# Reordering the rounds of two edge passes: gathers, one-hots, copies and parts take other places

**Trace summary.** How to read it: one execution, slowest core, us unless ns; L and a number is a source line. 1 busy time by engine, 2 the same in 40 slices (tenths; PEclk the granted TensorE clock), 3 DMA queues, 4 the chain that set the end, 5 groups by cost and what they waited for, 6 DMA issues and landing times. The chain is left out here.

```text
span 9578.8 us, 175193 instructions
## 1 busy us (share of the span) xinstructions
PE 5938.6 (62%) x41118; PEld 4548.2 (47%) x41119; DVE 4784.9 (50%) x14686; ACT 1635.8 (17%) x4790; POOL 3177.5 (33%) x3830
## 2 busy tenths in 40 slices
PE   2222214388888888787566666666666666665776
PEld 2222212277777777772444444443445444443222
DVE  7343335877767754446545454444443444444233
ACT  2000000011111111110222222211222222221000
POOL 2888870077777754440122222210111111110000
PEclk9999999998888865558566666676655566665887
DMA  1111113066666689984344333352221212221875
GB/s 40 25 27 27 24 29 56 12 147 141 137 136 139 137 104 92 95 99 157 79 95 95 95 95 95 95 189 80 57 57 56 57 56 56 57 56 44 342 292 209
DMA packets 901799, 928.93 MB, mean 97 GB/s; under 512 B 156112, under 2 KB 822800, under 8 KB 901303
## 3 DMA queue, kind: packets, MB, share of 16 engines
q1 hardware_dynamic: 614162, 778.23, 26.7%
q0 software_dynamic: 73216, 51.39, 10.5%
q10 hardware_dynamic: 214352, 98.41, 3.6%
HBM read 641.69 MB, written 284.95 MB: 97 GB/s over the span
## 5 line engine op out<-in xcount | busy, mean ns | idle before, releaser
L454 POOL DMA_INDIRECT WK<-y_d,WK x1488 | 1458.6, 980 | 465.0 <-issue 433.5
L461 POOL TENSOR_TENSOR WK<-WK 128x256 bf16<-128x256 f32 x744 | 515.8, 693 | 2432.7 <-ACT WK L1309 2432.7
L435 POOL DMA_INDIRECT slots<-small x800 | 997.5, 1247 | 239.1 <-issue 239.1
L1484 PE MATMUL ps<-WK 128*128 128x128 f32 x2976 | 789.9, 356 | 409.0 <-DVE WK L849 245.7
L849 DVE SCALAR_TENSOR_TENSOR WK<-WK,ps 128x256 f32<-128x256 f32 x1488 | 707.5, 475 | 384.1 <-DMA A_ds<-WK 224.3
L1408 PE MATMUL ps<-WK 25*125 25x25 f32 x1600 | 343.6, 381 | 859.5 <-DVE WK L704 859.5
L1621 PE MATMUL ps<-WK 128*128 128x64 bf16 x4464 | 407.1, 228 | 680.2 <-POOL WK L461 680.2
L1484 PEld LDWEIGHTS ps<-WK 128*128 128x128 f32 x2976 | 585.3, 244 | 496.9 <-DVE WK L849 446.1
L1689 PE MATMUL ps<-WK 128*128 128x64 bf16 x4464 | 447.9, 222 | 552.3 <-POOL WK L461 521.1
L1257 ACT ACTIVATE WK<-WK 128x64 f32<-128x64 f32 x1488 | 395.8, 336 | 2288.3 <-DMA WK<-y_d,WK 1596.8
L1408 PEld LDWEIGHTS ps<-WK 25*125 25x125 f32 x1600 | 338.8, 326 | 864.3 <-DVE WK L704 434.1
(11 more groups left out here) (334 smaller groups left out, 13361.3 us busy)
## 6 DMA issues: line engine op xcount, KB each, us to landing
WK<-dlrow_d SPq DMA_DIRECT2D x1116, 128.0 KB, 3.1
WK<-A_sd SPq DMA_DIRECT2D x125, 832.0 KB, 7.8
WK<-A_sd SPq DMA_DIRECT2D x125, 768.0 KB, 7.7
A_ds<-WK ACTq DMA_DIRECT2D x1488, 64.0 KB
A_sd<-WK SPq DMA_DIRECT2D x1488, 64.0 KB
h_d<-WK SPq DMA_DIRECT2D x372, 192.0 KB, 1.9
WK<-h_d SPq DMA_DIRECT2D x372, 192.0 KB, 3.1
WK<-slrow_d SPq DMA_DIRECT2D x372, 128.0 KB, 3.4
```

The source lines that it names most:

```text
L435: nc.gpsimd.indirect_dma_start(out=slots, out_offset=bass.IndirectOffsetOnAxis(ap=idx[:, b, k:k + 1], axis=0), in_=rec[:, b, k, :], in_off ...
L454: nc.gpsimd.indirect_dma_start(out=l_y[:, slot, k, :], out_offset=None, in_=table, in_offset=bass.IndirectOffsetOnAxis(ap=l_idx[:, slot, k ...
L461: nc.gpsimd.tensor_tensor(part(s4, 2), e_r[:, s4 % 2, :].rearrange("p (k d) -> p k d", d=D), part(s4, 1), ALU.subtract).then_inc(S(p + "_l ...
L1484: nc.tensor.matmul(ps[:, 5 + j, at:at + P], b_oS[:, b % 2, e], b_oD[:, s4, e], start=True, stop=True)
```

**Timings so far.**

- time, median of 3 runs: 9601.37 us (9596.07 to 9607.28)
- the profiled execution's own time: 9580.53 us
- its span: 9578.8 us
- TensorE matmul busy: 5938.6 us (62%)
- VectorE busy: 4784.9 us (50%)
- GpSimd busy: 3177.5 us (33%)
- ScalarE busy: 1635.8 us (17%)

**Reference program.**

```python
f = x[rows_src]
dsum = jax.ops.segment_sum(f, rows_dom, num_segments=n)
h = jnp.concatenate([f, dsum[rows_dom]], axis=-1) @ W_unite + b_unite
h = jax.nn.relu(_bn(h, g1, be1))
s = jax.ops.segment_sum(h, rows_dom, num_segments=n)
msg = jax.ops.segment_sum(s[src_e], dst_e, num_segments=n)
h2 = jnp.concatenate([h, msg[rows_dom]], axis=-1) @ W_gconv + b_gconv
h2 = jax.nn.relu(_bn(h2, g2, be2))
agg = jax.ops.segment_sum(h2, rows_src, num_segments=n)
```

**Modification.** In pass b TensorE issues the gather of tile n ahead of the scatter of tile n-3; before, the scatter came first. ScalarE starts its round with the copy of the scattered sum and then copies the first term, ahead of the high part. VectorE makes all one-hots of the gather at the start of its round and those of the scatter between the two sums, and GpSimd makes the low part ahead of its addition. In pass d VectorE makes both kinds of one-hots first, the sums work on tile n-1 in place of n-2 and the rest on n-2 in place of n-3; ScalarE copies the first term ahead of the turned rows, and its high and middle parts move one tile closer as well. TensorE's order in pass d stays.

```diff
@@ -462,15 +462,15 @@
                                         part(s4, 1), ALU.subtract).then_inc(S(p + "_lo"), 1)
 
             def round_b(i, b):
+                v, v4, _ = stage_of(i, b, 2)
+                if v is not None:
+                    low_part("b", v, v4)
                 w, w4, _ = stage_of(i, b, 4)
                 if w is not None:
                     col = bass.ds(dst_of(pool, w) * D, D)
                     pool.wait_ge(S("b_cp"), w + 1)
                     wait_count(pool, S("b_add"), w)
                     nc.gpsimd.tensor_tensor(NT_[2][:, col], NT_[2][:, col], e_a[:, w4 % 2, :], ALU.add).then_inc(S("b_add"), 1)
-                v, v4, _ = stage_of(i, b, 2)
-                if v is not None:
-                    low_part("b", v, v4)
             after(pool, "PQp")
             long_rounds(pool, round_b, 4)
 
@@ -1059,41 +1059,44 @@
                 n, s4, i4 = stage_of(i, b, 0)
                 u, u4, _ = stage_of(i, b, 1)
                 v, v4, _ = stage_of(i, b, 2)
-                if u is not None:
-                    dve.wait_ge(S("b_c"), u + 1)
-                    V.tensor_tensor(z_view(e_t), z_view(e_c[:, u4 % 2]), z_of("b", u4, 1), ALU.add).then_inc(S("b_t"), 1)
                 if n is not None:
                     dve.wait_ge(S(f"b_row{b % 2}"), (2 * i + b // 2 + 1) * 32)
                     wait_count(dve, S("b_z"), n - 1)
                     V.tensor_scalar(e_oST[:, b % 2, :], e_srow[:, b % 2, :], pcol[:], None, ALU.is_equal)
+                    V.tensor_scalar(e_oDT[:, b % 2, :], e_drow[:, b % 2, :], pcol[:], None, ALU.is_equal).then_inc(S("b_tr"), 1)
+                if u is not None:
+                    dve.wait_ge(S("b_c"), u + 1)
+                    wait_count(dve, S("b_s"), u)
+                    V.tensor_tensor(z_view(e_t), z_view(e_c[:, u4 % 2]), z_of("b", u4, 1), ALU.add).then_inc(S("b_t"), 1)
+                if n is not None:
+                    wait_count(dve, S("b_sc"), n - 3)
+                    scatter_onehots(dlf, n, s4).then_inc(S("b_o"), 1)
                 if u is not None:
                     dve.wait_ge(S("b_t"), u + 1)
                     wait_count(dve, S("b_hi"), u - 1)
                     V.tensor_tensor(z_view(e_s[:, u4 % 2, :].rearrange("p (k d) -> p k d", d=D)), z_view(e_t), z_of("b", u4, 2), ALU.add).then_inc(S("b_s"), 1)
-                if n is not None:
-                    V.tensor_scalar(e_oDT[:, b % 2, :], e_drow[:, b % 2, :], pcol[:], None, ALU.is_equal).then_inc(S("b_tr"), 1)
                 if v is not None:
                     dve.wait_ge(S("b_hi"), v + 1)
                     wait_count(dve, S("b_lo"), v - 1)
                     V.scalar_tensor_tensor(out=e_r[:, v4 % 2, :].rearrange("p (k d) -> p k d", d=D), in0=e_s[:, v4 % 2, :].rearrange("p (k d) -> p k d", d=D),
                                            scalar=0.0, in1=part(v4, 0), op0=ALU.max, op1=ALU.subtract).then_inc(S("b_r"), 1)
-                if n is not None:
-                    wait_count(dve, S("b_sc"), n - 3)
-                    scatter_onehots(dlf, n, s4).then_inc(S("b_o"), 1)
             dve.wait_ge(S("pr_mm"), PH)
             long_rounds(dve, round_b, 2)
 
             def round_d(i, b):
                 n, s4, i4 = stage_of(i, b, 0)
-                u, u4, _ = stage_of(i, b, 2)
-                v, v4, _ = stage_of(i, b, 3)
-                if u is not None:
-                    dve.wait_ge(S("d_c"), u + 1)
-                    V.tensor_tensor(z_view(e_t), z_view(e_c[:, u4 % 2]), z_of("d", u4, 1), ALU.add).then_inc(S("d_t"), 1)
+                u, u4, _ = stage_of(i, b, 1)
+                v, v4, _ = stage_of(i, b, 2)
                 if n is not None:
                     dve.wait_ge(S(f"d_row{b % 2}"), (2 * i + b // 2 + 1) * 16)
                     wait_count(dve, S("d_z"), n - 1)
                     V.tensor_scalar(e_oDT[:, b % 2, :], e_drow[:, b % 2, :], pcol[:], None, ALU.is_equal).then_inc(S("d_tr"), 1)
+                    wait_count(dve, S("d_sc"), n - 3)
+                    scatter_onehots(slf, n, s4).then_inc(S("d_o"), 1)
+                if u is not None:
+                    dve.wait_ge(S("d_c"), u + 1)
+                    wait_count(dve, S("d_s"), u)
+                    V.tensor_tensor(z_view(e_t), z_view(e_c[:, u4 % 2]), z_of("d", u4, 1), ALU.add).then_inc(S("d_t"), 1)
                 if u is not None:
                     dve.wait_ge(S("d_t"), u + 1)
                     wait_count(dve, S("d_hi"), u - 1)
@@ -1103,9 +1106,6 @@
                     wait_count(dve, S("d_lo"), v - 1)
                     V.scalar_tensor_tensor(out=e_r[:, v4 % 2, :].rearrange("p (k d) -> p k d", d=D), in0=e_s[:, v4 % 2, :].rearrange("p (k d) -> p k d", d=D),
                                            scalar=0.0, in1=part(v4, 0), op0=ALU.max, op1=ALU.subtract).then_inc(S("d_r"), 1)
-                if n is not None:
-                    wait_count(dve, S("d_sc"), n - 3)
-                    scatter_onehots(slf, n, s4).then_inc(S("d_o"), 1)
 
             dve.wait_ge(S("b_add"), M)
             mark(V.memset(cols[:, 22:23], 0.0), "s")
@@ -1156,7 +1156,7 @@
             link(V.tensor_copy(wc2p[D:P, 0, :], wc2p[0:D, 0, :]))
             link(V.tensor_copy(wc2p[0:D, 1, :], wc2p[0:D, 0, :]))
             mark(V.tensor_copy(wc2p[D:P, 2, :], wc2p[0:D, 0, :]), "Rp")
-            long_rounds(dve, round_d, 3)
+            long_rounds(dve, round_d, 2)
             after(dve, "accd")
             mark(V.tensor_copy(NT_[2], psN), "accdN")
             after(dve, "accd_ps")
@@ -1309,18 +1309,18 @@
                 nc.scalar.activation(part(v4, 1), e_r[:, v4 % 2, :].rearrange("p (k d) -> p k d", d=D), ACT.Copy).then_inc(S(p + "_mid"), 1)
 
             def round_b(i, b):
-                u, u4, ui = stage_of(i, b, 1)
-                if u is not None:
-                    wait_count(act, S(f"b_out{u4}"), ui * 16)
-                    high_part("b", u, u4)
-                n, s4, _ = stage_of(i, b, 0)
-                if n is not None:
-                    first_sum("b", n, s4)
                 w, w4, _ = stage_of(i, b, 4)
                 if w is not None:
                     act.wait_ge(S("b_sc"), w + 1)
                     wait_count(act, S("b_add"), w - 1)
                     nc.scalar.activation(e_a[:, w4 % 2, :], ps[:, w4 % 2, 0:D], ACT.Copy).then_inc(S("b_cp"), 1)
+                n, s4, _ = stage_of(i, b, 0)
+                if n is not None:
+                    first_sum("b", n, s4)
+                u, u4, ui = stage_of(i, b, 1)
+                if u is not None:
+                    wait_count(act, S(f"b_out{u4}"), ui * 16)
+                    high_part("b", u, u4)
                 v, v4, _ = stage_of(i, b, 2)
                 if v is not None:
                     middle_part("b", v, v4)
@@ -1336,21 +1336,20 @@
             to_sb("RN", NT_[2], psN)
 
             def round_d(i, b):
+                u, u4, _ = stage_of(i, b, 1)
+                if u is not None:
+                    first_sum("d", u, u4)
                 n, s4, _ = stage_of(i, b, 0)
                 if n is not None:
                     act.wait_ge(S("d_T"), n + 1)
                     wait_count(act, S("d_z"), n - 1)
                     nc.scalar.activation(e_hT[:, s4 % 2, :], ps[:, 6 + s4 % 2, 0:HP // 2].bitcast(bf16), ACT.Copy).then_inc(S("d_hT"), 1)
-                f, f4, _ = stage_of(i, b, 1)
-                if f is not None:
-                    first_sum("d", f, f4)
-                u, u4, _ = stage_of(i, b, 2)
                 if u is not None:
                     high_part("d", u, u4)
-                v, v4, _ = stage_of(i, b, 3)
+                v, v4, _ = stage_of(i, b, 2)
                 if v is not None:
                     middle_part("d", v, v4)
-            long_rounds(act, round_d, 3)
+            long_rounds(act, round_d, 2)
             std("bnt_std", cols[:, 3:4], cols[:, 1:2], "bnt_var")
             std("bnl_std", cols[:, 3:4], cols[:, 1:2], "bnl_var")
             std("ln1_std", stat[:, 1, :], stat[:, 1, :], "ln1_var")
@@ -1611,6 +1610,17 @@
             after(pe, "PQp")
 
             def round_b(i, b):
+                n, s4, _ = stage_of(i, b, 0)
+                if n is not None:
+                    db, sbs = blocks_of(pe, n)
+                    pe.wait_ge(S("b_tr"), n + 1)
+                    wait_count(pe, S("b_s"), n - 1)
+                    for k in range(H):
+                        e = slice(k * P, (k + 1) * P)
+                        o = z_tile("b", s4, k)
+                        nc.tensor.matmul(o, e_oST[:, s4 % 2, e], Pp[:, bass.ds(sbs[k] * 3 * D, 3 * D)], start=True, stop=False)
+                        last = nc.tensor.matmul(o, e_oDT[:, s4 % 2, e], Qp[:, bass.ds(db * 3 * D, 3 * D)], start=False, stop=True)
+                    last.then_inc(S("b_z"), 1)
                 x, x4, _ = stage_of(i, b, 3)
                 if x is not None:
                     pe.wait_ge(S("b_lo"), x + 1)
@@ -1627,17 +1637,6 @@
```

(11 more changed lines are left out.)

**Outcome.** New time over old: 0.8445, so faster.

The kernel takes 8109.66 us (8103.44 to 8115.77, 4 runs) against 9604.33 us before: a ratio of 0.8445, 95% interval 0.8430 to 0.8459, or 1495 us less.

What follows compares the result with a forecast made beforehand. A loop closing once per round bounds the kernel; opened, TensorE's own work does. Savings of 1.35 us (b) and 1.4 us (d) over 372 rounds, 1,023 us off 9601 us, leave about 8580 us, range 8390 to 8880 us.

Steps and rivals of the forecast that it cites:

- the right loop: Both passes: gather, first copy and middle part on ScalarE, low part on GpSimd, scatter, next gather; closes once per round.
- The wait that was to go: TensorE's wait for GpSimd's low part (L461), 1.78 us a round in pass b and 1.38 us in d, disappears.
- TensorE's own time as the floor of a round: With the loop open, TensorE's own work bounds a round: 2.92 us in pass b, 3.86 us in d.
- The single sum buffer of pass d: In pass d gather, copy, two sums and next gather stay a loop, but one shorter than 4.5 us.
- Which part opens the loop: In b the next gather ahead of the scatter, in d parts made one round earlier; saving 1.35 + 1.4 us a round.
- The way to a slower kernel: If the loop still closes, early scatter one-hots add 0.73 and 0.74 us a round: 547 us, about 10150 us; slower 0.04.
- Pass b's row loads: Row loads follow one-hots through SyncE and DMA, with little slack at 3 us; pass b put at 3.4, not 2.97 us.

**Why the forecast named the right loop and missed the time.**

The main cause of the 1495 us: a loop over TensorE, ScalarE, VectorE and GpSimd that closed once per round no longer does, because two steps work together. One is that TensorE gathers ahead of its scatter in pass b, and that in pass d the parts are made one round earlier. The other is that VectorE makes its one-hots ahead of the sums. These two alone, with ScalarE and GpSimd in their order of before, gave a ratio of 0.8438; the whole change gave 0.8445. Out of the opened loop comes a second gain: TensorE's granted clock rose from 0.62 to 0.93 in b and from 0.61 to 1.00 in d. The loop is the larger part: with the transposes and the gather of pass d issued twice, about as long as they were before, and three unused matmuls behind each scatter of pass b, the kernel still took 1154 us less than the kernel before.

- **The wait that was to go went: right.** The forecast read that TensorE stood still for 1.78 us (b) and 1.38 us (d) a round until GpSimd's low part came. In the kernel after, TensorE's listed waits for GpSimd total 3.4 us in b and 2.0 us in d.
- **TensorE's own time as the floor of a round: the right limit in pass d, at a wrong length. This is the step that failed, and the larger miss.** The forecast took the waits out of a round and left all else as it was, 4.57 us in d, which holds TensorE's steps at their length before. Those were lengths at a granted clock of 0.61, a mix with more of the 1.2 GHz level than of 2.4 GHz. With TensorE no longer standing still the clock of pass d is at 2.4 GHz throughout (1.00). In the timelines the gather takes 0.99 us in place of 1.87 us and the transposes 0.45 us in place of 0.84 us; scatter and register load up to the next gather take 1.85 us as before. These add up to the whole round, 3.29 us there and 3.38 us on average, in place of the forecast 4.55. With the transposes and the gather issued twice, so that the two took 2.65 us against 2.71 us before, pass d took 1612 us in place of 1255, or 4.34 us a round: near the forecast. Pass d saved 891 us in place of 521 us (1.4 x 372), 370 of the 470 us by which the time fell below the forecast; about 357 us (1612 - 1255) of it are the clock, through the length of TensorE's own steps.
- **The single sum buffer of pass d: not the limit, as forecast.** The forecast held that gather, copy, two sums and next gather stay a loop, but one shorter than 4.5 us. In the timeline of the kernel after, gather, copy and sums take 2.48 us of the 3.29 us round (7004.20 to 7006.68). The second sum is done at least 0.46 us before the next gather starts, in every round. Where a gather did wait for the sum, in the kernel with the new orders but the old places and lags, it started 0.15 us after it.
- **TensorE's busy share hides that limit.** With its columns doubled by matmuls that nobody waits for, the kernel took 8145.39 us (ratio 0.8523), 42 us more in pass d, and TensorE was busy 99% of that pass. The added matmuls ran while TensorE's sequencer prepared its next steps: the scatter took 0.51 us in place of 1.22 us. So the 28% of pass d in which TensorE is idle in the kernel after (909 of 1255 us are busy) were no room for longer steps.
- **The clock is a gain on top of the open loop, not the gain.** Six filler matmuls a round in the old kernel brought the clock to 1.00 and 0.95, with the loop closed, and saved 423 us.
- **Which part opens the loop: only half named.** The forecast credited the gather's place and the shorter lag, and counted the early one-hots only as a risk. With those two alone the kernel took 8856.51 us, 695 us less than before; with VectorE's order added, 1492 us less. Without the early one-hots the gather's one-hots stood behind the sums of the gather before, and with them the row load and the `h_d` load queued behind it: TensorE waited 351 us for `h_d` in pass d and 362 us for one-hots in pass b.
- **The way to a slower kernel: a true mechanism, not this kernel's case.** The forecast priced early one-hots in a loop that still closes at 547 us more, about 0.74 us a round in either pass. With the new orders but the old places and lags the kernel took 849 us more, 801 of it in pass d and 43 in pass b. In d the sums and the next gather waited behind one-hots that waited for the scatter, and 0.69 of the 2.16 us more a round came from ScalarE, which copied the turned rows ahead of the high part; the forecast had no price for that.
- **Pass b's row loads: the right doubt, too dear.** The forecast put a round of b at 3.4 us, above its sum of 2.97, because of the loads' turn. It took 3.20 us. VectorE waits 167 us in the pass for the row load, and TensorE 232 us for the gather's one-hots that follow it; scatters made longer by three matmuls left the pass at 1170 us, so the scatter's length doesn't set it. Pass b saved 601 us in place of 502 us (1.35 x 372), the other 99 us of the miss. Whether the higher clock has a part in that is not shown.

The Trainium skill, "TensorE: Matmul & The Clock Gate", Part 1, says that the throttled level is the default and that activity releases it. The trace agrees: filler matmuls that compute nothing of use raised the clock of pass b from 0.62 to 1.00. By that rule the forecast should have held a second gain for any change that takes TensorE's waits away; the size of it had to be measured here.

**What to carry to other kernels.**

Where TensorE runs at the low clock and waits once in every round, its durations in the trace are no floor: price its steps at both clock levels, and count what its queue does between them as well, here 0.46 us of register load a round that no busy share shows. When a step is moved earlier in a software pipeline, move what it waits for as well, or the wait comes back elsewhere: here early gathers needed early one-hots, since those also free the buffers of the next loads. The new orders without the early gather and the shorter lag cost 849 us, so the parts of such a change are tried together before one of them is thrown out.

**What was not expected of the hardware.**

Some of the scatter one-hots, four a round, now take up to three times as long. The view of their line, before and then after (duration ns as min/median/max):

```profile
L1055 DVE TENSOR_SCALAR WK<-iotab,slf x1488: 244/249/256, 6584.2 to 8728.5; 128x128 bf16<-128x128 bf16 x186
```

```profile
L1055 DVE TENSOR_SCALAR WK<-iotab,slf x1488: 239/248/766, 5999.1 to 7254.6; 128x128 bf16<-128x128 bf16 x186
```

The median stays (249 and 248 ns), the longest goes from 256 to 766 ns. In the timeline of after the four one-hots (7004.16 to 7005.31) overlap GpSimd's subtraction (7004.56, 0.71 us); before, the two didn't meet, and four took 0.74 us. The Trainium skill, "SBUF — State Buffer", "Who interferes with whom", states that VectorE in a two-port mode and GpSimd take turns at one pair of ports, each for a whole instruction. The trace agrees with that in the sign and in the size (at most 518 ns more, less than one GpSimd operation of 0.71 us); no run here took GpSimd's operation away, so it is not shown. In the kernel with the new orders but the old lags, where the two did not meet in the timeline of pass d either, the longest was 256 ns.

The scatter of pass d does not follow the clock: its 12 matmuls took 1.30 us in the kernel before, 1.24 us in the filled one at a clock of 0.95, and 1.22 us after at 1.00, while the gather nearly halved. With the columns doubled it took 0.51 us at the same clock of 1.00, so most of the 1.22 us is not columns: in the kernel after, the idle time listed in front of the scatter's instructions is issue, 334.8 us in the pass.
